# Row maxima sent to the score bank as three bf16 pieces by sixteen small matmuls

## The chip, the cores and the metric

The kernel runs on the 8 NeuronCores of one Trainium2 chip. Each core has TensorE (PE in the profile; PEld is its weight load), VectorE (DVE), ScalarE (ACT), GpSimd (POOL) and the DMA queues of SyncE (SP). The metric is device microseconds of the slowest core. The cores don't exchange data: every core computes the first layer for all 32 sequences, since a routing statistic of that layer needs all tokens, and the rest for its own 4 sequences, which stand first in its inputs.

## The reference, cut to what matters

```python
x = x + L0_attn(layernorm(x), ...)          # 16 heads of 8, softmax(q k^T / sqrt(8)) v
x = x + L0_xattn(layernorm(x), ctx, ...)    # keys and values from ctx
x = x + L0_ffn(layernorm(x), ...)           # 8 experts, top 2, means over all tokens
x = x + L1_attn(layernorm(x), ...)
x = x + L1_xattn(layernorm(x), ctx, ...)
x = x + L1_ffn(layernorm(x), ...)           # quantised linears and a convolution
```

x is (32, 64, 128) in fp32: 32 sequences of 64 tokens. The change lies in the first two lines. Both are attentions over 64 keys with 16 heads of width 8. The softmax is computed with the row maximum taken off: exp((score - max) / sqrt(8)).

## The kernel before

**Items and steps.** The first layer is a software pipeline. An item is 256 tokens (4 sequences); items 0 to 7 are the self-attention of the 8 groups of tokens, items 8 to 15 their cross-attention, so `ITEMS` is 16 and `PAIRS` is 8. A loop over steps i = -3 to 20 is written out on each engine (`pipe_pe`, `pipe_dve`, `pipe_act`, `pipe_pool`), and each engine runs its own list in order, with semaphores between them. In step i TensorE computes the natural scores of item i, the transposed scores of items i-1 and i-2, the values of item i-2 and the projections of item i+2. From step 11 on it also transposes the heads of item i-3, applies the output projection and computes the router's logits.

**Scores twice.** Heads are in 4 groups of 4; group g has its 32 channels in partitions 32g to 32g+31. The natural scores (query in the partition, key along the free dimension; L1566, into `psS`) serve only for the row maximum, by a VectorE reduction over 128x1024 (`pipe_max`, L1419, into `maxes`). The transposed scores (key in the partition; L1595, into `psT`) are what ScalarE takes through Exp (`pipe_exp`, L1721). The maximum has to be taken off them along the other axis. So TensorE transposes `maxes` (L1605, into `psQ`), VectorE copies the result out of PSUM, spread over 4 heads with a sign mask, to `maxwide` (128x512, fp32, L1426), and four matmuls with a 0/1 weight `maxpick` (L1583) write minus the maximum into every element of `psT`, onto which the transposed scores accumulate.

**A block.** `pipe_block(pe, i, half)` does this for two of the four head groups. With half 0 it holds the natural scores of groups 0 and 1 of item i and the transposed scores of groups 2 and 3 of item i-2; with half 1, the natural ones of groups 2 and 3 of item i and the transposed ones of groups 0 and 1 of item i-1. So natural and transposed scores of one block stand on different row groups of the array. All these matmuls use tiles of 32 rows and 64 columns. In fp32 each has two records in the trace. A step has two blocks: block 0, then the values of the first half (L1618), token transposes (L1525), block 1, values of the second half, projections (L1541, L1542, L1553), the transpose of the maxima (L1605).

**The other engines in a step.** VectorE: `maxwide` of item i-1, first maxima, normalisation statistics (ending in `in_vareps`, L1364), second maxima, then `rsum`, `heads` and, for items 0 to 7, the residual add of x and heads (L1451; two SBUF operands); behind them in steps 2 to 9 the weight work of the last layer (`weights_dve`: L966 to L972; `taps_dve`: L978). GpSimd: the key mask `kx` (L1782), the query mask `qx` (L1788), three small normalisation operations, x plus bias (L1796). ScalarE: the first Exp, the heads copy (L1739, from step 11), tokens, the second Exp, the normalisation, the projections' copies, the values' copy.

## Time and profile before

| | |
|---|---|
| median of 3 runs (271.12 to 274.52) | 273.3 us |
| the profiled execution | 274.22 us |
| its span on the slowest core (6) | 272.4 us |
| spans of the 8 cores | 266.7 to 272.4 us |
| PE busy | 238.3 us (87%) |
| PEld busy | 167.5 us (61%) |
| DVE busy | 166.6 us (61%) |
| ACT busy | 134.2 us (49%) |
| POOL busy | 119.1 us (44%) |

The busy share is an average over stages. The pipeline of the first layer runs from about 8 us to 185 us; the expert network, the second layer and the last layer follow, as chains in which one engine works at a time. TensorE's granted clock is 1.0 of 2.4 GHz for most of the pipeline, and half of it in places. A matmul's recorded duration includes its run through the array, so the distance between the starts of two matmuls tells more of the rate than the duration does.

### The profile page before, as it was taken

Reading aid. Unit: us, or ns where it says so; the run is one execution under the profiler, and the core shown is the slowest. Engines: PE = TensorE matmul, PEld = TensorE weight load, DVE = VectorE, ACT = ScalarE, POOL = GpSimd, SP = SyncE. Lnnn points to the kernel's source line nnn. Section 1 sums busy time; section 2 is a strip of 40 time slices with the busy share of each in tenths; the row PEclk is TensorE's granted clock in tenths of the full one; section 3 lists DMA queues with packets and bytes.
Section 4 is the critical chain, followed back from the end, with each engine's and each line's share of the span. In section 5 each row is a group of like instructions: output and inputs, shape, how many; then the busy total and the mean of one; then the engine's idle time right before and its main releaser. Section 6 shows DMA issues by size and latency. Waiting matters only on the chain.

```text
span 272.4 us, 7954 instructions; the slowest of 8 cores (266.7 to 272.4 us)
## 1 busy us (share of the span) xinstructions
PE 238.3 (87%) x3320; PEld 167.5 (61%) x3320; DVE 166.6 (61%) x410; ACT 134.2 (49%) x262; POOL 119.1 (44%) x156
## 2 busy tenths in 40 slices
PE   5579999999997999999999999649879985778892
PEld 3335666767764767768776767528757763546431
DVE  4224468767899579777847542358465732956534
ACT  3343455756654445775575434553435633664042
...
DMA packets 1619, 9.58 MB, mean 35 GB/s; under 512 B 176, under 2 KB 560, under 8 KB 1072
## 3 DMA queue, kind: packets, MB, share of 16 engines
...
## 4 chain that ended last, share of the span: by engine, by line
PE 69%; DVE 12%; issue 7%; ACT 5%; DMA 3%; POOL 2%; POOLq 0%; SPq 0%; DVEq 0%; ACTq 0%
PE psO L1618 11%; PE psT L1595 9%; PE psS L1566 8%; PE psT L1583 7%; PE psK L1541 4%; PE psV L1553 3%; DMA x<-x_tiles 3%; PE psK L1542 3%; PE psS L1031 2%; PE psS L584 2%; PE psK L1525 2%; PE psQ L1657 2%; PE psQ L569 1%; PE psV L1637 1%; PE psS L505 1%
## 5 line engine op out<-in xcount | busy, mean ns | idle before, releaser
L1419 DVE TENSOR_REDUCE maxes<-psS 128x16 f32<-128x1024 f32 x32 | 39.1, 1222 | 19.4 <-PE psS L1566 19.3
L1782 POOL TENSOR_TENSOR kx<-kT,w_A 128x1024 f32<-128x1024 f32 x16 | 32.1, 2004 | 28.9 <-ACT kT L1713 28.9
L1566 PE MATMUL psS<-kx,qT 32*64 32x256 f32 x512 | 39.3, 425 | 1.0 <-DVE maxes L1419 0.8
L1583 PE MATMUL psT<-maxwide,maxpick 32*64 32x512 f32 x256 | 36.1, 635 | 1.6 <-DVE maxwide L1426 1.6
L1595 PE MATMUL psT<-qx,kT 32*64 32x256 f32 x512 | 34.8, 387 | 0.0
L1788 POOL TENSOR_TENSOR qx<-qT,w_A 128x1024 f32<-128x1024 f32 x16 | 30.3, 1895 | 6.5 <-PE psT L1595 5.6
L1721 ACT ACTIVATE shifted<-psT 128x1024 f32<-128x1024 f32 x16 | 16.4, 1024 | 26.7 <-PE psT L1595 26.6
L1595 PEld LDWEIGHTS psT<-qx,kT 32*64 32x64 f32 x512 | 19.7, 135 | 13.1 <-issue 8.1
L1721 ACT ACTIVATE probs<-psT 128x1024 f32<-128x1024 f32 x16 | 16.4, 1024 | 21.4 <-PE psT L1595 21.4
L1566 PEld LDWEIGHTS psS<-kx,qT 32*64 32x64 f32 x512 | 18.3, 143 | 7.4 <-issue 4.6
L1618 PEld LDWEIGHTS psO<-vbd,probs 128*64 128x64 f32 x512 | 17.0, 143 | 5.9 <-issue 5.9
L1380 ACT ACTIVATE xn<-x,in_shift,in_rstd 128x128 f32<-128x128 f32 x32 | 13.9, 483 | 12.0 <-POOL in_shift L1373 8.0
L1618 PEld LDWEIGHTS psO<-vbd,shifted 128*64 128x64 f32 x512 | 16.2, 138 | 4.9 <-issue 4.9
L1618 PE MATMUL psO<-vbd,probs 128*64 128x18 f32 x512 | 18.6, 216 | 0.0
L1370 POOL TENSOR_TENSOR c_rstd<-c_vareps,minus_half 128x2 f32<-128x2 f32 x8 | 5.5, 693 | 28.7 <-DVE c_vareps L1364 28.5
L1618 PE MATMUL psO<-vbd,shifted 128*64 128x18 f32 x512 | 17.8, 212 | 0.0
L1370 POOL TENSOR_TENSOR in_rstd<-in_vareps,minus_half 128x2 f32<-128x2 f32 x16 | 11.2, 699 | 14.4 <-DVE in_vareps L1362 9.4
L1426 DVE TENSOR_TENSOR maxwide<-psQ,w_A 128x512 f32<-128x512 f32 x16 | 11.0, 688 | 9.5 <-PE psQ L1605 8.0
L327 PE MATMUL psK<-ones 128*128 128x256 bf16 x94 | 13.4, 274 | 2.8 <-DVE esums L717 1.4
L307 POOL TENSOR_TENSOR rstd<-vareps,minus_half 128x2 f32<-128x2 f32 x3 | 2.1, 697 | 29.6 <-DVE vareps L301 29.6
L1732 ACT ACTIVATE vbd<-psV 64x256 f32<-64x256 f32 x32 | 12.7, 396 | 2.0 <-PE psV L1553 1.6
L1457 DVE TENSOR_TENSOR logits<-psQ,w_C 128x16 f32<-128x16 f32 x8 | 1.4, 175 | 18.8 <-PE psQ L1657 18.8
...
## 6 DMA issues: line engine op xcount, KB each, us to landing
...
w_C<-weights_C SPq DMA_DIRECT2D x1, 1256.0 KB, 19.8
...
```

The source lines that it names most:

```text
L327: nc.tensor.matmul(bank[:, 0:2 * P], halves[:, 0:P], halves, start=True, stop=True)
L1370: nc.gpsimd.tensor_tensor(b.rstd[:], b.vareps[:], minus_half[:], ALU.pow).then_inc(n.rstd.sem, 1)
L1380: nc.scalar.activation(b.xn[:, a, :], src(a), ACT.Identity, bias=b.shift[:, a, :], scale=b.rstd[:, a, :]).then_inc(n.normed.sem, 1)
L1419: nc.vector.tensor_reduce(maxes[:, k % 2, 2 * half:2 * half + 2, 0:2 * HG], psSS[:, :].rearrange("p (g r m) -> p g r m", g=2, m=S), AX.X, ...
L1566: last = nc.tensor.matmul(psS[g % 2][o:o + 64, (b // 2) * 256:(b // 2) * 256 + 256], qT4[rows_of(g), k % 4, batch(b)], kx2[rows_of(g), k % ...
L1583: nc.tensor.matmul(psT[g % 2][64 * e:64 * e + 64, :], maxpick[rows_of(g), e, :], maxwide[rows_of(g), m % 2, :], start=True, stop=False)
L1595: last = nc.tensor.matmul(psT[g % 2][64 * e:64 * e + 64, n * 256:n * 256 + 256], kT4[rows_of(g), m % 4, batch(b)], qx2[rows_of(g), m % 2, ...
L1618: last = nc.tensor.matmul(psO[64 * n:64 * n + 64, head * 2 * VW:(head + 1) * 2 * VW], ring[:, g, n * 256 + h * S:n * 256 + h * S + S], vbd ...
L1721: nc.scalar.activation(probsTring[k % 2][:, 2 * half:2 * half + 2, :].rearrange("p g n -> p (g n)"), psTT[:, :], ACT.Exp, scale=DH ** -0.5 ...
L1732: nc.scalar.activation(vbd3[r, k % 3, :, :, e, 0:DH], psV[r, 0:2 * D].rearrange("p (t h d) -> p t h d", t=2, d=DH), ACT.Copy).then_inc(t.v ...
L1782: nc.gpsimd.tensor_tensor(kx2[:, k % 2, :, :], bc(kT4[:, k % 4, :], 1, HG), bc(w("headmask"), 2, TOK), ALU.mult).then_inc(t.kx.sem, 1)
L1788: nc.gpsimd.tensor_tensor(qx2[:, k % 2, :, :], bc(qT4[:, k % 4, :], 1, HG), bc(w("headmask"), 2, TOK), ALU.mult).then_inc(t.qx.sem, 1)
```

## The change

1. `maxwide` (128x512, fp32) and `maxpick` go. `pipe_max_parts` on VectorE, behind the second maxima of an item, splits each maximum: the upper 16 bits of the fp32 number are read as a bf16 number, and the rest (maximum minus that) is written beside it in `maxes`, twice. Slots 0 to 7, 8 to 15 and 16 to 23 of each group then hold three numbers whose upper halves sum to the maximum.
2. The transpose reads only the upper halves: 128x128 in bf16 with a bf16 identity. It now waits for the second subtraction (`t.parts`).
3. VectorE copies the transposed pieces out of PSUM as they are (`pipe_max_copy`, 128x128, bf16, `maxT`).
4. In a block, 16 matmuls (4 heads, 2 key halves, 2 groups) with the constant `maxsel` (-1 at the three pieces of one head) and 128 columns of `maxT` write minus the maximum into `psT`.
5. The order within a block: natural scores of the first two batches, the 16 small matmuls, transposed scores n = 0, natural scores of the last two batches, transposed scores n = 1. The wait for the transposed maxima and for Exp stands behind the first natural scores.

```diff
-        maxwide = sb("maxwide", [P, 2, 2 * HG * S])
-        maxpick = sb("maxpick", [P, 2, S])
+        maxT = sb("maxT", [P, 2, P], BF16)
+        maxsel = sb("maxsel", [P, 2 * HG, S], BF16)
...
+        def upper_half(tile):
+
+            return tile.bitcast(BF16).rearrange("p g (s two) -> p g s two", two=2)[:, :, :, 1]
+
+        def pipe_max_parts(dve, k):
+
+            ring = maxes[:, k % 2, :, :]
+            for part in range(2):
+                known, left = ring[:, :, 2 * HG * part:2 * HG * (part + 1)], ring[:, :, 2 * HG * (part + 1):2 * HG * (part + 2)]
+                wait(dve, (t.rowmax, t.parts)[part], 2 * k + 2 - part)
+                nc.vector.tensor_tensor(left, known, upper_half(ring)[:, :, 2 * HG * part:2 * HG * (part + 1)],
+                                        ALU.subtract).then_inc(t.parts.sem, 1)
+
+        def pipe_max_copy(dve, k):
 
             wait(dve, t.max_ps, k + 1)
             wait(dve, t.tsc, 2 * (k - 1))
-            nc.vector.tensor_tensor(maxwide[:, k % 2, :].rearrange("p (t h q) -> p t h q", t=2, h=HG),
-                                    bc(psQ[:, 0:P].rearrange("p (t q) -> p t q", t=2), 2, HG),
-                                    bc(bc(w("maxsign"), 1, 2), 3, S), ALU.mult).then_inc(t.wide.sem, 1)
+            nc.vector.tensor_copy(maxT[:, k % 2, :], psQb[:, 0:P]).then_inc(t.maxT.sem, 1)
...
             if there(i):
                 pipe_max(dve, i, 1)
+                pipe_max_parts(dve, i)
...
+        def subtract_maxima(pe, k, scored):
+
+            for h in range(HG):
+                for e in range(2):
+                    for g in scored:
+                        shift = psT[g % 2][64 * e:64 * e + 64, :].rearrange("p (n h q) -> p n h q", n=2, h=HG)[:, :, h, :]
+                        nc.tensor.matmul(shift, maxsel[rows_of(g), HG * e + h, :],
+                                         maxT[rows_of(g), k % 2, :].rearrange("p (n q) -> p n q", n=2), start=(h == 0), stop=False)
...
-            if there(m):
-                if m == 0:
-                    pe.wait_ge(init.consts.sem, init.consts.at(2))
-                wait(pe, t.wide, m + 1)
-                wait(pe, t.qx, m + 1)
-                wait(pe, t.exp, 2 * m + over)
-                for e in range(2):
-                    for g in scored:
-                        nc.tensor.matmul(psT[g % 2][64 * e:64 * e + 64, :], maxpick[rows_of(g), e, :], maxwide[rows_of(g), m % 2, :],
-                                         start=True, stop=False)
...
-                natural_scores(pe, i, [(g, b) for b in range(PB) for g in (2 * half, 2 * half + 1)]).then_inc(t.nat.sem, 1)
+                natural_scores(pe, i, [(g, b) for b in range(2) for g in fresh])
             if there(m):
...
+                wait(pe, t.maxT, m + 1)
+                wait(pe, t.qx, m + 1)
+                wait(pe, t.exp, 2 * m + over)
+                subtract_maxima(pe, m, scored)
+                transposed_scores(pe, m, scored, 0)
+            if there(i):
+                natural_scores(pe, i, [(g, b) for b in range(2, PB) for g in fresh]).then_inc(t.nat.sem, 1)
+            if there(m):
+                transposed_scores(pe, m, scored, 1).then_inc(t.tsc.sem, 1)
...
-            nc.tensor.transpose(psQ[:, 0:P], maxes[:, k % 2, :, :].rearrange("p g s -> p (g s)"), ident).then_inc(t.max_ps.sem, 1)
+            nc.tensor.transpose(psQb[:, 0:P], upper_half(maxes[:, k % 2, :, :]), identb[:]).then_inc(t.max_ps.sem, 1)
```

TensorE's list in an ordinary step of the self-attention, before: the token transposes, block 1 (spreading, natural scores, transposed scores) and the values of the second half.

```order
L1525 MATMUL psK<-w_A,xn 128x128 x2
L1583 MATMUL psT<-maxwide,maxpick 64x512 x4
L1566 MATMUL psS<-kx,qT 64x256 x8
L1595 MATMUL psT<-qx,kT 64x256 x8
L1618 MATMUL psO<-vbd,probs 64x18 x16
```

The same place with the change (L1539 are the token transposes, L1580 the natural and L1589 the transposed scores, L1599 the new small matmuls, L1644 the values).

```order
L1539 MATMUL psK<-w_A,xn 128x128 x2
L1580 MATMUL psS<-kx,qT 64x256 x4
L1599 MATMUL psT<-maxT,maxsel 64x2x64 x16
L1589 MATMUL psT<-qx,kT 64x256 x4
L1580 MATMUL psS<-kx,qT 64x256 x4
L1589 MATMUL psT<-qx,kT 64x256 x4
L1644 MATMUL psO<-vbd,probs 64x18 x16
```

The spreading has moved behind the first half of the natural scores, and the two kinds of scores alternate in groups of four.

VectorE's list, before, from the statistics of a step to the first maxima of the next.

```order
L1362 TENSOR_SCALAR in_vareps<-in_mv 128x2
L1419 TENSOR_REDUCE maxes<-psS 128x2x8
L1435 RECIPROCAL rsum<-psO 128x32
L1439 TENSOR_TENSOR heads<-psO,rsum 128x256
L1451 TENSOR_TENSOR x<-heads,x 128x256
L1426 TENSOR_TENSOR maxwide<-psQ,w_A 128x512
L1419 TENSOR_REDUCE maxes<-psS 128x2x8
```

The same place with the change.

```order
L1363 TENSOR_SCALAR in_vareps<-in_mv 128x2
L1421 TENSOR_REDUCE maxes<-psS 128x2x8
L1434 TENSOR_TENSOR maxes<-maxes 128x4x8 x2
L1448 RECIPROCAL rsum<-psO 128x32
L1452 TENSOR_TENSOR heads<-psO,rsum 128x256
L1464 TENSOR_TENSOR x<-heads,x 128x256
L1441 COPY maxT<-psQ 128x128
L1421 TENSOR_REDUCE maxes<-psS 128x2x8
```

Two subtractions (L1434) stand between the second maxima and `rsum`, and a copy (L1441) stands where the spreading product stood.

## Rows read from the trace of the kernel before

**Rows 1.** Page, costliest groups (line, engine, names, shapes, count | busy, mean ns | idle).

```profile
L1583 PE MATMUL psT<-maxwide,maxpick 32*64 32x512 f32 x256 | 36.1, 635 | 1.6 <-DVE maxwide L1426 1.6
...
L1426 DVE TENSOR_TENSOR maxwide<-psQ,w_A 128x512 f32<-128x512 f32 x16 | 11.0, 688 | 9.5 <-PE psQ L1605 8.0
```

**Rows 2.** Busy time by stretch: steps 5 and 8 (then granted clock, DMA share, GB/s).

```profile
58.70:66.53 7.83, 7.83 (x157) 5.63 (x156) 5.92 (x14) 4.62 (x9) 4.80 (x6) 1.00 0.01 2
...
82.38:95.06 12.68, 10.91 (x157) 7.43 (x156) 9.58 (x16) 5.22 (x12) 6.02 (x7) 0.77 0.01 1
```

**Rows 3.** TensorE's waits, 16 to 172 us: total, times, longest.

```profile
PE psT L1583 <- DVE maxwide L1426: 1.6, 1, 1.6
PE psS L1566 <- DVE maxes L1419: 0.8, 1, 0.8
PE psV L1553 <- DVE wmean L954: 0.3, 1, 0.3
```

**Rows 4.** Timeline, TensorE, block 0 of step 14 (start us, us, engine, line, names).

```profile
138.43 0.66 PE L1583 MATMUL psT<-maxwide,maxpick 32*64 32x512 f32 x4
138.46 0.66 PE L1566 MATMUL psS<-kx,qT 32*64 32x256 f32 x8
138.91 0.61 PE L1583 MATMUL psT<-maxwide,maxpick 32*64 32x512 f32 x4
...
139.34 1.04 PE L1595 MATMUL psT<-qx,kT 32*64 32x256 f32 x16
```

**Rows 5.** Timeline, TensorE: short matmuls one behind the other, two places.

```profile
131.40 1.11 PE L1618 MATMUL psO<-vbd,shifted 128*64 128x18 f32 x32
...
266.00 0.40 PE L1063 MATMUL psT<-identb,hi 128*128 128x128 bf16 x4 [0.67 <-DVE hi L1056]
```

**Rows 6.** Groups of VectorE by shape, the whole span.

```profile
L1470 DVE CAST identb<-w_A 128x128 bf16<-128x128 f32 x1 | 0.2, 227 | 1.9 <-DMA w_A<-weights_A 1.9
...
L742 DVE TENSOR_TENSOR recipz<-recipz 128x32 f32<-128x32 f32 x1 | 0.2, 191 | 0.0
```

**Rows 7.** Timeline, step 5: VectorE, GpSimd and TensorE's block 1.

```profile
59.98 1.23 DVE L1419 TENSOR_REDUCE maxes<-psS 128x16 f32<-128x1024 f32 x1 [0.49 <-PE psS L1566]
...
62.02 0.66 PE L1566 MATMUL psS<-kx,qT 32*64 32x256 f32 x8
...
63.28 1.23 DVE L1419 TENSOR_REDUCE maxes<-psS 128x16 f32<-128x1024 f32 x1 [0.53 <-PE psS L1566]
...
63.91 0.63 POOL L1796 TENSOR_TENSOR x<-x,w_A 128x256 f32<-128x256 f32 x1
...
65.03 0.36 DVE L1435 RECIPROCAL rsum<-psO 128x32 f32<-128x32 f32 x1 [0.53 <-PE psO L1618]
...
65.95 0.42 DVE L1451 TENSOR_TENSOR x<-heads,x 128x256 f32<-128x256 f32 x1
...
66.63 2.09 POOL L1782 TENSOR_TENSOR kx<-kT,w_A 128x1024 f32<-128x1024 f32 x1 [2.09 <-ACT kT L1713]
```

**Rows 8.** Timeline, VectorE beside GpSimd's key mask, starts of steps 10 and 13.

```profile
103.09 1.75 DVE L978 TENSOR_TENSOR taps<-w_F 128x1536 f32<-128x1536 f32 x1
...
103.43 3.17 POOL L1782 TENSOR_TENSOR kx<-kT,w_A 128x1024 f32<-128x1024 f32 x1 [1.99 <-ACT kT L1713]
...
129.25 2.17 POOL L1782 TENSOR_TENSOR kx<-kT,w_A 128x1024 f32<-128x1024 f32 x1 [1.81 <-ACT kT L1713]
...
129.59 1.86 DVE L515 TENSOR_TENSOR biasprod<-w_D 128x16 f32<-128x16 f32 x1
```

**Rows 9.** Timeline, VectorE: weight work at the start of step 7.

```profile
74.58 2.06 DVE L969 TENSOR_SCALAR w_F<-w_F,wmean 128x512 f32<-128x512 f32 x1
```

**Rows 10.** Timeline, step 14: ScalarE, and TensorE's output projection.

```profile
140.46 1.02 ACT L1721 ACTIVATE probs<-psT 128x1024 f32<-128x1024 f32 x1
141.38 0.47 ACT L1739 ACTIVATE headsT<-psV,w_B 128x256 f32<-128x256 f32 x1
...
142.00 0.61 PE L1637 MATMUL psV<-w_B,headsT 128*128 128x128 f32 x4
```

38 lines of the change are left out of this document (20 added, 18 removed).

## The prediction

> **What bounds the kernel now.** I read the costliest groups first. The group L1583, whose four matmuls spread the row maxima over the score bank, holds 36.1 us of TensorE; 256 records are 8 per block, so there are 32 blocks [rows 1]. The busy times by step come next. In an ordinary step (58.70 to 66.53) TensorE is busy 7.83 of 7.83 us, VectorE 5.92, ScalarE 4.62, GpSimd 4.80: TensorE sets the pace. Step 8 (82.38 to 95.06) is different: 12.68 us long, TensorE busy 10.91, granted clock 0.77 [rows 2]. TensorE's waits give the reason: in all the steps it waits three times for another engine, each time VectorE, and the longest (1.6 us) is for `maxwide` in step 8 [rows 3]. So TensorE bounds nearly everything up to 172 us, and VectorE takes over where the weight work of the last layer is put into its queue. Behind 172 us nothing is touched.
>
> Inside one block I read the timeline of TensorE. The four spread matmuls run at once, on two row groups and two column halves, in two passes: 138.43 and 138.91. The transposed scores, on the same tiles of the array, start at 139.34. The natural scores use the other row groups and run beside the spreading (from 138.46). So the chain that sets the block is 0.91 us of spreading (139.34 - 138.43), then the transposed scores, 1.04 us [rows 4].
>
> **The change, part by part.**
>
> *Spread matmuls.* Four fp32 ones of 512 columns go, 16 bf16 ones of 128 columns come: four rounds on each of the same four tiles. The trace has no such mixture, so I bound it. Whole-array bf16 pairs of load and matmul with 128 columns: four in 0.40 us, each 0.22 long, so (0.40 - 0.22) / 3 = 0.06 us per pair. The value matmuls, alternating over two column halves: 32 records in 1.11 us, 0.035 us each [rows 5]. If the four tiles overlap as the rows of the block show, four rounds cost 4 x 0.06 = 0.24 us; if pairs can only be started every 0.035 us, 16 x 0.035 = 0.56; if nothing overlaps, 16 x 0.06 = 0.96. The four spread matmuls of before started together [rows 4], so I lean to the low end and take 0.29 (0.24 and a little for the first load). The saving is **s = 0.91 - 0.29 = 0.62 us per block**, with 0.35 (overlap half used) and -0.05 (none) as the other ends. The Trainium skill, TensorE: Matmul & The Clock Gate, section Back-to-back issue gap, gives about 81 ns for each load and matmul pair with 128 columns in a sustained stream. By that figure, an estimate, 16 in a row would cost 1.30 us, and the block would lose 0.39 us; its later section on packing has tiles overlap, as our rows do.
>
> *Interleaving.* The natural chain starts with its first two batches and needs about 0.95 us; it runs beside the other row groups wherever it stands, so I cost it at nothing. But the natural matmuls now stand ahead of the waits for `maxT` and `exp`, and the spreading stands behind the natural ones' wait for VectorE's maxima. Where VectorE is late, the spreading no longer fills that wait.
>
> *VectorE.* `maxwide` goes: 0.69 x 16 [rows 1]. A copy of 128x128 comes, nearest a 128x128 cast at 0.23, and two subtractions of 32 elements, nearest 128x32 at 0.19 each, 0.22 with the gap to the next [rows 6]. Per step: -0.69 + 0.23 + 0.44 = about 0. VectorE gets no shorter, while TensorE's step falls from 7.83 to 7.83 - 2 x 0.62 = 6.6. The two subtractions stand ahead of `rsum`. In step 5 the second maxima end at 64.51, `rsum` waits till 65.03 [rows 7]: that gap of 0.52 hides 0.44 today. It is gone when TensorE's values arrive 0.62 earlier.
>
> *The shared port.* A subtraction reads two SBUF operands, which `maxwide` (one from PSUM) did not. In the trace such an instruction stands still while GpSimd works: `biasprod`, 16 elements from two SBUF operands, took 1.86 us beside a `kx` mask of 129.25 to 131.42 [rows 8]. The Trainium skill, SBUF — State Buffer, section Who interferes with whom, says a Vector instruction with two SBUF inputs and a GpSimd instruction that reads SBUF shut each other out for a whole instruction; by that rule, the trace agrees. Now the order in steps 2 to 9. Measured from the start M of the second maxima (63.28), GpSimd's x plus bias runs M+0.63 to M+1.26, the residual add of x and heads starts at M+2.67, `kx` at M+3.35 [rows 7]. With the change `kx` comes at M+2.73 (the block is 0.62 shorter), and x plus bias, held by GpSimd's own queue since `qx`, moves to M+1.25. There it meets the subtractions, which want to start just then. If they wait for it: 1.88 + 0.44 + 0.92 (from `rsum` 65.03 to the residual 65.95) = M+3.24, behind `kx`, so the residual stands till M+4.6, and the next first maxima start at M+5.3 in place of M+3.9 (59.98 + 7.83 - 63.28 = 4.53, less 0.62). They have 0.2 us of slack (61.21 to 62.02, less 0.62), so TensorE waits about 1.2 us and the whole gain of the step is gone. If they get through first, the residual starts at M+2.61 and wins by 0.1. After a late step the order turns in VectorE's favour again, so I take half and half.
>
> *The weight work.* L969 (2.06 us, mostly a wait for `kx`) and its like in steps 6 to 8, and `taps` (1.75 us, two SBUF operands) in step 9 [rows 8, 9], stand behind the residual. `taps` starts at 103.09, before `kx` today; with `kx` 0.62 earlier it falls behind it and ends some 2 us later, beyond what TensorE has to spare.
>
> *ScalarE, steps 11 to 16.* In step 14 the chain `exp` 140.46, `headsT` copy 141.38 to 141.85, out projection 142.00 has hardly a gap, and ScalarE had no idle time ahead of that `exp`: it came straight from its normalisation of the step before [rows 10]. A first block that ends earlier gains nothing there; the second one keeps its 0.62.
>
> **The sum.** Step 1 (slow clock, waits on the maxima) 0.4; step 2, 0.9; steps 3 and 5, 0.75 each (1.24, or near 0.2); step 4, 0.1 (its wait for `wmean`, 0.3 today [rows 3], grows by what TensorE gains and the subtractions add); steps 6 to 8, -0.7 (VectorE-bound; +0.6, then about 0.3 and 1.0 lost to the longer queue and to spreading that no longer fills the wait); step 9, 0.9; step 10, -1.0 (+1.0 against 2 for `taps`); the second blocks of steps 11 to 16 give 6 x 0.62 = 3.7; their first blocks and the one of step 17 give 0.6, 0.2, 0.2, 0, 0.3, 0.3 and 0.6 = 2.2. Together 8.0 us, out of 19.8 (32 x 0.62) that leave TensorE. The profiled execution took 274.2 us, 0.9 above the median of the three runs (273.3): 274.2 - 8.0 = 266.2, and I say **266**.
>
> **Rivals.**
> - *The port does not bite.* The subtractions slip in ahead of GpSimd. Then steps 2, 3, 5 and 9 give 1.2 each, steps 6 to 8 about 0, step 10 gives 0.85: 12.6 in all, **261 to 262 us**. For it: the race is won or lost by 0.1 us. Against: `biasprod` [rows 8]. 0.20.
> - *Half the overlap*, s = 0.35: about 0.56 of the parts that scale with s: **270 us**. For it: the value matmuls [rows 5]. 0.14.
> - *The clock.* In step 8 TensorE stood for some 2 us and the clock fell to 1.2 GHz (0.77 over the step, [rows 2]): 0.23 x 12.68, doubled, is 5.8 us spent at 1.2 GHz, half of it lost. With the longer waits of steps 8 and 10 it may fall once more or for longer: +3 to 5 us, **270 us**. 0.18.
> - *Nothing moves.* The pairs do not overlap, 0.06 each, 0.96 against 0.91: **274 to 275 us**. 0.04.
> - *Slower.* The 16 pairs follow one another at more than 0.057 us (0.91 / 16), the point from which this decides. An isolated group shows 0.40 / 4 = 0.10 as the ceiling [rows 5]; at the middle, 0.08, a block costs 1.28, 0.37 more, and with about 26 blocks on the path +10: **284 us**. Against: tiles start together [rows 4]. 0.06.
>
> **Chances.** My forecast has 0.38. A measurement of this kernel can tell about 2% from no change. Faster by over 2% (below 267.8): three quarters of 0.38, 0.20 and a little of the clock and half-overlap cases, 0.53; slower by over 2% (above 278.8): 0.06; within 2%: 0.41. The range runs from 260.5, below the case without the port, to 272.5, above the 270 of clock and half overlap; left out are the last two rivals and some of the clock's.
>
> **What would show it.** The gap between the first spread matmul and the first transposed score in a block: 0.3 (mine), 0.55 (half), 0.95 (none). The durations of the subtractions: some at 0.2, some at 0.5 or more beside x plus bias; the residual add at 0.42 or near 2 beside `kx`. Steps 11 to 16 shorter by 0.6 to 1.2 each, steps 7 and 10 no shorter. A second fall of the granted clock before 100 us would make me wrong upwards, subtractions never held downwards.

## The result, and the profile after

The changed kernel takes **280.1 us** (median of 4 runs, 279.62 to 280.51) against 273.3 us for the kernel before: a ratio of 1.0266, 95% interval 1.0198 to 1.0334. It is slower, by 2.7%; whether by more than 2% the interval just leaves open. The forecast was 266 us, in a range to 272.5. The profiled execution took 279.87 us, its slowest core is core 3. The 273.3 us and all ratios in this document are taken over undisturbed executions alone, so a ratio times 274 need not give the median beside it.

The page of the profile (block 1, the clock row of block 2, one line of block 4, two groups of block 5):

```profile
PE 235.7 (85%) x3576; PEld 174.5 (63%) x3576; DVE 167.5 (60%) x442; ACT 134.7 (48%) x262; POOL 120.3 (43%) x156
...
PEclk9757995799968996899669999857979995995796
...
PE 54%; DVE 22%; issue 11%; ACT 7%; DMA 3%; POOL 2%; POOLq 0%; SPq 0%; DVEq 0%; ACTq 0%
...
L1580 PE MATMUL psS<-kx,qT 32*64 32x256 f32 x512 | 48.7, 450 | 11.6 <-DVE maxes L1421 11.6
...
L1599 PE MATMUL psT<-maxT,maxsel 32*64 32x128 bf16 x512 | 14.6, 235 | 0.0
```

The spreading group of [rows 1] (36.1 us) is gone and the small matmuls L1599 hold 14.6. Yet TensorE's busy time fell by only 2.6 us (238.3 before), since more of the rest now runs at half the clock: the mean granted clock of this core is 0.845, and it was 0.908 on the core profiled before. Ahead of the natural scores L1580 stand 11.6 us of idle time, all of it behind VectorE's maxima.

The waits of TensorE on core 3, 16 to 180 us:

```profile
PE psS L1580 <- DVE maxes L1421: 11.6, 7, 3.1
PE psQ L1673 <- issue: 2.1, 1, 2.1
PE psV L1663 <- ACT headsT L1765: 1.9, 1, 1.9
PE psV L1567 <- DVE wmean L955: 0.8, 1, 0.8
```

The line of L1673 is a wait for VectorE too: these are the route tokens of step 13, which need `maxT`, and its copy ends at 133.70, 0.1 us before they start. Before, TensorE waited 1.6 us for `maxwide` and 0.8 for the maxima, once each [rows 3]. The busy times by step, steps 2 to 10 and step 13 (columns as in [rows 2]: stretch, length, busy time and instructions of PE, PEld, DVE, ACT, POOL, granted clock):

```profile
30.54:37.33 6.79, 6.79 (x173) 5.38 (x172) 5.38 (x13) 5.25 (x11) 5.39 (x6) 1.00 0.10 37
37.33:49.47 12.14, 10.04 (x174) 7.74 (x172) 8.30 (x18) 5.36 (x12) 5.88 (x7) 0.67 0.02 4
49.47:58.33 8.86, 8.05 (x175) 6.07 (x174) 5.10 (x15) 5.02 (x9) 6.17 (x7) 0.87 0.01 2
58.33:65.04 6.71, 6.71 (x174) 5.28 (x172) 4.63 (x14) 4.58 (x9) 4.46 (x6) 1.00 0.02 5
65.04:72.96 7.92, 6.81 (x173) 5.34 (x172) 6.93 (x17) 4.72 (x11) 5.73 (x6) 1.00 0.01 2
72.96:86.03 13.07, 9.97 (x173) 7.73 (x171) 10.57 (x20) 5.15 (x11) 5.95 (x7) 0.74 0.01 1
86.03:92.75 6.72, 6.72 (x173) 5.29 (x172) 4.63 (x14) 4.42 (x10) 5.22 (x6) 1.00 0.03 6
92.75:100.64 7.89, 6.78 (x174) 5.31 (x172) 6.93 (x16) 4.72 (x11) 5.73 (x6) 1.00 0.01 2
100.64:112.55 11.91, 9.61 (x174) 7.35 (x172) 8.18 (x15) 5.17 (x12) 7.35 (x7) 0.74 0.01 3
...
128.87:143.42 14.55, 12.45 (x185) 10.01 (x184) 9.75 (x19) 6.04 (x13) 6.55 (x7) 0.67 0.01 2
```

An undisturbed step is now 6.71 us against 7.83: the block did get shorter. But four steps (3, 7, 10, 13) take 11.9 to 14.6 us, where before there was one long step [rows 2]. Each long step is made of a wait of 2 to 3 us and a stretch at the lower level of the clock (1.2 GHz; 0.67 over steps 3 and 13 as a mean). The busy time gives the size of the clock's part: in step 3 TensorE is busy 10.04 us for the same work that takes 6.7 to 6.8 at full clock, so 3.3 of the 5.4 us that the step is too long are the clock, 2.1 the wait. The low level lasts into step 4 (0.87), which is busy some 0.9 us longer for it: the same step takes 7.10 us busy in run 15 below.

What is late in step 3, VectorE's and then GpSimd's timeline:

```profile
36.03 0.74 DVE L1434 TENSOR_TENSOR maxes<-maxes 128x32 f32<-128x32 f32 x2
...
37.08 0.42 DVE L1452 TENSOR_TENSOR heads<-psO,rsum 128x256 f32<-128x256 f32 x1
37.60 2.06 DVE L1464 TENSOR_TENSOR x<-heads,x 128x256 f32<-128x256 f32 x1
...
40.91 1.21 DVE L1421 TENSOR_REDUCE maxes<-psS 128x16 f32<-128x1024 f32 x1
```

```profile
35.86 0.64 POOL L1822 TENSOR_TENSOR x<-x,w_A 128x256 f32<-128x256 f32 x1
37.49 1.89 POOL L1808 TENSOR_TENSOR kx<-kT,w_A 128x1024 f32<-128x1024 f32 x1 [0.99 <-ACT kT L1739]
```

The first subtraction meets x plus bias (0.74 us for the two, 0.42 where nothing is in the way). The residual add then starts 0.11 us behind `kx` and takes 2.06 us in place of 0.42. Behind it stand two sums of the last layer's weights (L949, L950, 1.2 us together, as in the kernel before), then the copy of `maxT`; the first maxima end at 42.12, and TensorE's next natural matmul starts at 42.26 after 2.10 us idle. In step 7 it is a weight operation, L969, that starts 0.08 us behind `kx`, and L970 behind it stands beside `qx` (2.00 us); TensorE waits 3.1 us:

```profile
73.20 2.12 DVE L969 TENSOR_SCALAR w_F<-w_F 128x512 f32<-128x512 f32 x1
```

```profile
73.12 1.92 POOL L1808 TENSOR_TENSOR kx<-kT,w_A 128x1024 f32<-128x1024 f32 x1 [1.51 <-ACT kT L1739]
```

In steps 10 and 13 it is the same with other operations. Their groups in the kernel before and in the changed one (groups by line, busy time and mean ns):

```profile
L978 DVE TENSOR_TENSOR taps<-w_F 128x1536 f32<-128x1536 f32 x1 | 1.8, 1751 | 0.0
L514 DVE TENSOR_TENSOR biascols<-w_D 128x512 f32<-128x512 f32 x2 | 1.3, 682 | 0.0
```

```profile
L1434 DVE TENSOR_TENSOR maxes<-maxes 128x32 f32<-128x32 f32 x32 | 6.5, 204 | 1.1
L1464 DVE TENSOR_TENSOR x<-heads,x 128x256 f32<-128x256 f32 x8 | 5.0, 630 | 0.8
L979 DVE TENSOR_TENSOR taps<-w_F 128x1536 f32<-128x1536 f32 x1 | 3.4, 3449 | 0.0
L515 DVE TENSOR_TENSOR biascols<-w_D 128x512 f32<-128x512 f32 x2 | 3.0, 1532 | 0.0
```

`taps` doubled from 1.75 to 3.45 us. Of the two `biascols` products the first takes 0.68 us as before, and the second takes 2.38: it starts at 129.40, 0.37 us behind `kx`, where before it started 0.27 us ahead of it (core 3; the 1532 ns are the mean of a short and a long one). The residual, `taps` and `biascols` read two SBUF operands; L969 reads one tensor and stands as well.

The other cores say the same. In step 3 the residual starts 0.11 to 0.17 us behind `kx` on cores 0, 2, 3, 5 and 6, and the step takes 12.1 us there; on cores 1, 4 and 7 it starts ahead, and the step takes 7.0 to 7.1. In step 13 the second `biascols` product is behind `kx` on all eight, and all eight have 13.6 to 14.6 us.

Not all of the distance lies in these steps. The part behind step 15, which the change leaves alone but for the blocks of steps 16 and 17, takes 113.2 to 119.1 us on the eight cores of this one execution. Core 6 is later than core 3 at the end of step 15 (160.5 and 159.0) and ends 4.4 us ahead of it (the rest of cores 3 and 6):

```profile
159.01:278.10 119.09, 98.21 (x980) 70.55 (x979) 61.90 (x174) 51.91 (x104) 23.96 (x36) 0.84 0.01 2
```

```profile
160.50:273.70 113.20, 89.76 (x980) 64.50 (x979) 61.79 (x174) 51.72 (x104) 23.89 (x36) 0.93 0.01 3
```

The instructions are the same; the granted clock is 0.84 on one and 0.93 on the other. In the kernel before this rest took 114.4 to 117.2 us. So the time of the slowest core carries some us that no step of the change accounts for.

### The profile page after: what moved, and what is told of

Same layout as the page of the kernel before. It is cut to its first block, busy times and chain, and to the rows that moved or that the text cites. A ratio compares the mean times of both kernels' runs of the same rounds, so it can differ in the third digit from the quotient of the medians.

```text
span 278.1 us, 8498 instructions; the slowest of 8 cores (269.6 to 278.1 us)
## 1 busy us (share of the span) xinstructions
PE 235.7 (85%) x3576; PEld 174.5 (63%) x3576; DVE 167.5 (60%) x442; ACT 134.7 (48%) x262; POOL 120.3 (43%) x156
## 4 chain that ended last, share of the span: by engine, by line
PE 54%; DVE 22%; issue 11%; ACT 7%; DMA 3%; POOL 2%; POOLq 0%; SPq 0%; DVEq 0%; ACTq 0%
PE psS L1580 9%; PE psO L1644 8%; DVE maxes L1421 7%; PE psT L1589 5%; PE psK L1555 3%; DMA x<-x_tiles 3%; PE psK L1556 2%; PE psV L1567 2%; PE psS L1032 2%; PE psT L1599 2%; PE psQ L1683 2%; PE psV L1663 2%; PE psS L585 2%; PE psK L570 1%; PE psQ L570 1%
## 5 line engine op out<-in xcount | busy, mean ns | idle before, releaser
L1580 PE MATMUL psS<-kx,qT 32*64 32x256 f32 x512 | 48.7, 450 | 11.6 <-DVE maxes L1421 11.6
L1808 POOL TENSOR_TENSOR kx<-kT,w_A 128x1024 f32<-128x1024 f32 x16 | 30.9, 1929 | 31.3 <-ACT kT L1739 31.3
L1589 PE MATMUL psT<-qx,kT 32*64 32x256 f32 x512 | 39.6, 420 | 0.0
L1580 PEld LDWEIGHTS psS<-kx,qT 32*64 32x64 f32 x512 | 24.2, 146 | 21.3 <-issue 15.8
L1814 POOL TENSOR_TENSOR qx<-qT,w_A 128x1024 f32<-128x1024 f32 x16 | 32.9, 2059 | 4.4 <-PE psT L1589 4.2
L1644 PEld LDWEIGHTS psO<-vbd,shifted 128*64 128x64 f32 x512 | 18.5, 154 | 6.0 <-issue 6.0
L1644 PEld LDWEIGHTS psO<-vbd,probs 128*64 128x64 f32 x512 | 17.0, 143 | 6.3 <-issue 6.3
L1644 PE MATMUL psO<-vbd,shifted 128*64 128x18 f32 x512 | 20.2, 224 | 0.0
L1381 ACT ACTIVATE xn<-x,in_shift,in_rstd 128x128 f32<-128x128 f32 x32 | 14.0, 486 | 11.8 <-POOL in_shift L1374 11.7
L1644 PE MATMUL psO<-vbd,probs 128*64 128x18 f32 x512 | 18.6, 216 | 0.0
L1371 POOL TENSOR_TENSOR in_rstd<-in_vareps,minus_half 128x2 f32<-128x2 f32 x16 | 11.2, 699 | 14.9 <-DVE in_vareps L1363 9.7
L1589 PEld LDWEIGHTS psT<-qx,kT 32*64 32x64 f32 x512 | 16.5, 145 | 0.5
L1599 PE MATMUL psT<-maxT,maxsel 32*64 32x128 bf16 x512 | 14.6, 235 | 0.0
L328 PEld LDWEIGHTS psK<-ones 128*128 128x128 bf16 x94 | 8.8, 105 | 5.3 <-DVE esums L718 1.4
## 6 DMA issues: line engine op xcount, KB each, us to landing
context<-ctx_T SPq DMA_DIRECT2D x1, 1024.0 KB, 15.8
```

The costliest lines, as they stand in the source:

```text
L328: nc.tensor.matmul(bank[:, 0:2 * P], halves[:, 0:P], halves, start=True, stop=True)
L1371: nc.gpsimd.tensor_tensor(b.rstd[:], b.vareps[:], minus_half[:], ALU.pow).then_inc(n.rstd.sem, 1)
L1381: nc.scalar.activation(b.xn[:, a, :], src(a), ACT.Identity, bias=b.shift[:, a, :], scale=b.rstd[:, a, :]).then_inc(n.normed.sem, 1)
L1580: last = nc.tensor.matmul(psS[g % 2][o:o + 64, (b // 2) * 256:(b // 2) * 256 + 256], qT4[rows_of(g), k % 4, batch(b)], kx2[rows_of(g), k % ...
L1589: last = nc.tensor.matmul(psT[g % 2][64 * e:64 * e + 64, n * 256:n * 256 + 256], kT4[rows_of(g), k % 4, batch(b)], qx2[rows_of(g), k % 2, ...
L1599: nc.tensor.matmul(shift, maxsel[rows_of(g), HG * e + h, :], maxT[rows_of(g), k % 2, :].rearrange("p (n q) -> p n q", n=2), start=(h == 0) ...
```

## The experiments

Each run is compared with the kernel before on its own chip. "Old" is the block order of before, "new" the interleaved one.

| run | maxima | order | subtractions | VectorE's other work | median us | ratio (95%) |
|---|---|---|---|---|---|---|
| changed kernel | small | new | yes | in place | 280.1 | 1.027 (1.020 to 1.033) |
| 1 | small | old | yes | in place | 280.3 | 1.025 (1.019 to 1.031) |
| 2 | spread | new | no | in place | 281.1 | 1.026 (1.021 to 1.031) |
| 3 | small | new | yes | moved | 268.2 | 0.979 (0.972 to 0.986) |
| 4 | small | new | yes | in place, filler on TensorE | 277.1 | 1.011 (1.007 to 1.016) |
| 5 | spread | old | no | moved | 267.9 | 0.979 (0.972 to 0.986) |
| 6 | small | old | yes | moved | 267.4 | 0.977 (0.970 to 0.984) |
| 7 | small | new | yes | moved, residual in place | 266.9 | 0.978 (0.971 to 0.985) |
| 8 | small | new | yes | moved, weights later | 258.6 | 0.945 (0.938 to 0.953) |
| 9 | spread | old | no | as 8 | 269.4 | 0.973 (0.969 to 0.978) |
| 10 | small | new | yes | as 8, residual in place | 263.7 | 0.955 (0.951 to 0.959) |
| 11 | small | new | yes | as 8, delayed | 275.4 | 0.990 (0.985 to 0.994) |
| 12 | spread | old | no | as 9, delayed | 275.3 | 1.005 (1.003 to 1.007) |
| 13 | small | new | yes | as 10, two residuals moved | 258.8 | 0.948 (0.941 to 0.956) |
| 14 | spread | old | yes, unused | in place | 274.7 | 1.002 (0.999 to 1.005) |
| 15 | small | new | no | in place | 263.1 | 0.962 (0.958 to 0.967) |

### Which part costs: runs 1, 2, 14 and 15

Run 1 puts the block order of before back into the changed kernel:

```diff
-            if there(i):
-                natural_scores(pe, i, [(g, b) for b in range(2) for g in fresh])
             if there(m):
                 subtract_maxima(pe, m, scored)
-                transposed_scores(pe, m, scored, 0)
             if there(i):
-                natural_scores(pe, i, [(g, b) for b in range(2, PB) for g in fresh]).then_inc(t.nat.sem, 1)
+                natural_scores(pe, i, [(g, b) for b in range(PB) for g in fresh]).then_inc(t.nat.sem, 1)
             if there(m):
+                transposed_scores(pe, m, scored, 0)
                 transposed_scores(pe, m, scored, 1).then_inc(t.tsc.sem, 1)
```

> The changed kernel with the three pieces and the 16 small matmuls, but in the block's old order: small matmuls first, then all natural scores, then all transposed scores. Theory A (VectorE comes late in steps 3, 7, 10 and 13, TensorE waits for its maxima, and each wait drops the granted clock): the waits stay, since the order does not touch VectorE's list; 277 to 282 us, about the 280 of the changed kernel, with four falls of the clock. Rival B (the new order is to blame, since the small matmuls no longer fill the wait for the maxima): 272 to 275 us.

Ratio 1.025: nothing comes back, as theory A had it. Run 2 is the reverse, the new order in the kernel before, with its four spreading matmuls where the small ones stand:

> The kernel before (maxwide, four fp32 spreading matmuls) with only the new order in a block: half of the natural scores, spreading, transposed n = 0, other half, transposed n = 1. Theory A: TensorE's work per step is unchanged, so VectorE is not late anywhere new; within 1% of the kernel before, 272 to 276 us, with the one fall of the clock near 85 us. Rival B: clearly slower, 278 us or more.

Ratio 1.026, which is rival B's figure. Taken with run 1 it fits no single culprit: the order costs 7 us in one kernel and nothing in the other. Its wait and its long steps (TensorE's waits 30 to 104 us, then steps 7, 8 and 9, core 3):

```profile
PE psS L1566 <- DVE maxes L1419: 3.7, 2, 2.8
```

```profile
74.67:83.63 8.96, 8.06 (x156) 5.89 (x155) 7.45 (x15) 4.71 (x11) 5.53 (x6) 1.00 0.01 4
83.63:98.47 14.84, 12.03 (x157) 8.54 (x156) 9.56 (x16) 5.22 (x12) 5.93 (x7) 0.72 0.00 1
98.47:107.22 8.75, 8.75 (x157) 5.88 (x156) 5.59 (x13) 4.33 (x9) 5.11 (x6) 0.90 0.01 3
```

In the kernel before, the same core has 8.03, 13.10 and 7.83 us there. In the old order the spreading (1.0 us, twice that at half the clock) needs only `maxwide` and runs while VectorE still works on the maxima; in the new order it stands behind the natural matmuls that wait for them. With VectorE late in steps 7 and 8 the wait grows from 1.6 to 3.7 us, and the time at half clock reaches into step 9. These three steps are 3.6 us of the 7. Another 2.2 us are lost ahead of step 3: the slowest cores begin it at 44.7 to 45.0 us, with 10.25 us at clock 0.50 in step 1, and at 42.3 to 42.8 before. So the order takes away a cover that only a long spreading gives; with 0.24 us of small matmuls in its place there is hardly anything to cover with, which would explain why run 1 gets nothing back.

Run 14 adds only the two subtractions to the kernel before (its spreading ignores the pieces), run 15 takes only them out of the changed kernel:

```diff
             if there(i):
                 pipe_max(dve, i, 1)
+                pipe_max_parts(dve, i)
```

```diff
             if there(i):
                 pipe_max(dve, i, 1)
-                pipe_max_parts(dve, i)
```

> The kernel before, with its spreading and its block order, and the two subtractions of the pieces added behind the second row maxima of each step; the transpose waits for them, and the spreading ignores them. It is VectorE's new work alone, under the long block. If the longer block was the cover (theory A: VectorE has 1.4 us or more to spare under 7.83 us, and the subtractions are 0.4 to 0.9 us), it costs nothing in ordinary steps, and in step 8, which is late already, the subtractions add 0.4 to 0.9 us, with the 1.2 GHz stretch somewhat longer: 274 to 276 us. Rival (theory G: the subtractions, held by GpSimd's port use, are the cause by themselves, whatever the block): long steps appear in 3, 7, 10, 13 as in the changed kernel: 280 us or more.

> The changed kernel without its two subtractions a step: the lower pieces stay at zero, so the maxima are subtracted only to their upper halves (that part of the computation is left out). The block is the short one (6.71 us a step), and VectorE has its work of before, less 0.45 us of the old spreading product. If the lost cover is the cause (theory A): the residual of step 3, the weight operations of steps 7, 8 and 10 and the bias columns of step 13 still come late; long steps remain in at least three of these places, each with a 1.2 GHz stretch: 272 to 278 us. If the subtractions are the cause (theory G): no step is long but step 8: 265 us or less.

Under the long block the subtractions cost nothing (1.002; only the wait of step 8 grows, by 0.5 us); under the short one they cost everything: without them the changed kernel runs at 0.962, below my forecast, with them at 1.027. Neither theory had it: not the load, not the lost cover, but the two together. The end of step 15, as the median of the eight cores, says the same without the part behind it: 153.8 us before, 155.0 in run 14, 141.1 in run 15, 159.1 in the changed kernel. (The small matmuls of run 15 multiply zeros for the lower pieces. That this alone keeps the clock up is not excluded by run 15; run 8 below has the full pieces and clock 1.00 in steps 3 to 10.) Steps 3, 8, 10 and 13 of run 15 on core 3:

```profile
37.80:44.59 6.79, 6.79 (x174) 5.36 (x172) 6.43 (x15) 5.18 (x11) 5.39 (x6) 1.00 0.03 7
...
73.28:86.26 12.98, 10.03 (x173) 7.73 (x171) 9.13 (x16) 5.16 (x11) 5.96 (x7) 0.66 0.01 3
93.54:100.48 6.94, 6.78 (x174) 5.31 (x172) 6.83 (x12) 4.04 (x9) 6.60 (x6) 1.00 0.01 2
116.99:125.45 8.46, 8.36 (x186) 6.60 (x184) 7.01 (x16) 5.36 (x13) 5.92 (x6) 1.00 0.01 4
```

Steps 3, 10 and 13 take 6.79, 6.94 and 8.46 us in place of 12.14, 11.91 and 14.55. Only step 8 is long on this core, as it was before the change. The timeline at the end of step 9 of run 15 shows how near it is (two rows of VectorE, one of GpSimd):

```profile
93.02 0.42 DVE L1463 TENSOR_TENSOR x<-heads,x 128x256 f32<-128x256 f32 x1
93.36 1.75 DVE L979 TENSOR_TENSOR taps<-w_F 128x1536 f32<-128x1536 f32 x1
93.70 3.16 POOL L1806 TENSOR_TENSOR kx<-kT,w_A 128x1024 f32<-128x1024 f32 x1 [1.47 <-ACT kT L1737]
```

`taps` starts 0.34 us before `kx` and it is `kx` that stands (3.16 us in place of 1.89). Two subtractions are 0.42 us. With them `taps` starts 0.11 us behind `kx` (100.91 and 100.80 in the changed kernel) and it is VectorE that stands. The step is decided by that order, not by the 0.42 us. In the other three places the order turns in the same way: in run 15 the residual of step 3 starts 0.61 us ahead of `kx` (37.52 and 38.13), L969 0.33 ahead (65.28 and 65.61), and both `biascols` products take 1.28 us together.

### Curing it: runs 3, 5, 6 and 7

Run 3 moves VectorE's work of the changed kernel; run 5 does the same to the kernel before, as its control; run 6 is run 3 in the old order; run 7 is run 3 with the early residual left behind the heads:

```diff
             if there(i):
                 pipe_max(dve, i, 0)
+            if there(i - 3) and not second(i - 3):
+                pipe_residual(dve, i - 3)
...
                 pipe_heads(dve, i - 2)
-                if not second(i - 2):
-                    pipe_residual(dve, i - 2)
...
-            if 5 <= i < 9:
+            if 5 <= i < 11:
                 weights_dve(dve, i - 5)
-            if i == 9:
-                taps_dve(dve)
-            if i == PAIRS + 4:
+            if i == ITEMS:
                 dve_bias_columns(dve)
+                nc.vector.tensor_copy(selmat[:], w("C_sel", E8)).then_inc(c.selmat.sem, 1)
+            if i == ITEMS + 1:
+                taps_dve(dve)
```

> The changed kernel with work moved in VectorE's list: the residual add of x and heads stands behind the first maxima of the next step, the weight operations go one to a step (steps 5 to 10), the bias columns, the selection cast and the taps go to steps 16 and 17. Nothing is left out. Theory A: the waits in steps 7, 10 and 13 and their clock falls go, ordinary steps take 6.7 us; 260 to 267 us. Rival C (fewer columns and bf16 in place of fp32 drop the clock by themselves): the clock goes on falling and the time stays at 276 us or more.

> The kernel before, untouched in what it computes and in its block order, with the same VectorE work moved as in the run with moved work (the early residual behind the first maxima of the next step, the weight operations one to a step in steps 5 to 10, bias columns and the cast of the selection to step 16, the taps to step 17). It is the control for that run (268.15 us, with the new maxima). Before lost about 5.3 us in step 8 (13.10 us against 7.83) to one late VectorE and the 1.2 GHz stretch behind it, and 0.2 in step 7. If late VectorE is all that the move cures, this gives 273.3 - 5 = 268 us and the shorter blocks are worth nothing even with it cured (theory D: the steps are then bound by VectorE at 7.8 us and the shorter block has nothing to shorten). If the shorter blocks are worth what they measure where nothing is late (theory A: 6.8 against 7.83 us in steps 2 to 7, 8 us in all, less what VectorE keeps), this stays at 270 to 273 us, since the moved residual and weights cost before as much as they bring, and the difference to 268.15 is the change's own.

> The moved work with the pieces and small matmuls, but with the block order of before (subtractions of the maxima, then all natural scores, then all transposed ones). What the interleaving is worth once VectorE is seldom late. Theory F (the old order lets the subtraction of the maxima, 0.24 us, and nothing else run in the wait for the row maxima; in the new one the first natural half releases the exponentials earlier by nothing): the two orders are equal, 267 to 269 us. Rival: the interleaving delays the natural scores' end, on which VectorE's next maxima wait, by about 0.3 us a block (8 transposed matmuls run ahead of the second half); with VectorE at its limit in steps 8 to 10 (7.84 us) the old order then gains up to 0.3 us in each of those steps and two blocks of others, 265 to 267 us.

> The changed kernel with only the weight operations, bias columns, cast and taps moved; the early residual stays behind the heads, where the port is taken by GpSimd's kx. Tells the residual's share (step 3 took 12.14 us of 6.8 with a residual of 2.06 us, then 2.10 us of wait and a 1.2 GHz stretch) from the weights' share (steps 7, 10, 13 took 13.1, 11.9, 14.6 us). If the residual's wait matters by itself (theory A, port part): step 3 stays long at 12 us and the time is 268.15 + 5 = 272 to 274 us. If the weights alone were the cause of every late maximum: 268 to 269 us.

Runs 3 and 5 have the same ratio, 0.979; run 3 misses my 260 to 267 us, and run 5 is where theory D has it. So late VectorE is what the changed kernel lost by, and yet with this arrangement the shorter block gains nothing. Step 8 of run 3 on core 3 shows one reason (9 and 10 are like it):

```profile
86.66:94.50 7.84, 6.79 (x174) 5.32 (x172) 7.63 (x16) 4.83 (x11) 5.66 (x6) 1.00 0.01 2
```

VectorE is busy 7.63 of 7.84 us: it is the bound now, at the length that TensorE had before. The other reason is that every core of run 3 still has one or two steps of 10.4 to 11.2 us at a granted clock of 0.54 to 0.73 (among steps 5, 6, 9 and 10), and no core of run 5 has one. Run 6 (0.977) says that in the whole time the order is worth nothing either way, though by another split: steps 8 to 10 take 7.66 us and step 11 takes 9.9, in place of 7.84 and 8.0 to 8.3. Run 7 (0.978) came out below both of its forecasts. It says that the weight work is the larger part and the residual's place changes nothing here: on four cores step 3 is still 12 us, on the others it is not, and they lose elsewhere (9.6 to 11.4 us in step 5).

### The version that wins: runs 8, 9, 10 and 13

Run 8 puts the six weight operations into steps 11 to 16, where ScalarE and the routing set the step, and takes the wait for `wmean` away:

```diff
-            if 5 <= i < 11:
-                weights_dve(dve, i - 5)
+            if 11 <= i < 17:
+                weights_dve(dve, i - 11)
...
-            nc.tensor.matmul(psV[:, 2 * P - 2:2 * P], ones[:], wsum[:], start=True, stop=True).then_inc(f.wsum_ps.sem, 1)
-            pe.wait_ge(f.wstep.sem, f.wstep.at(1))
+            nc.tensor.matmul(psO[:, 510:512], ones[:], wsum[:], start=True, stop=True).then_inc(f.wsum_ps.sem, 1)
```

> The moved work once more, with the six weight operations put into steps 11 to 16 (in the run with moved work they stood in 5 to 10), and the sum of the weights' sizes multiplied into a corner of psO in step 4, where the mean is read between the reciprocal and the heads, so that the value projection waits for nothing. In the run with moved work steps 8 to 10 were 7.84 us with VectorE busy 7.6 of them, step 6 10.66 us (a late maximum at 64.65 and a 1.2 GHz stretch), step 4 8.80 with 1.7 us waited for the mean. If VectorE's load is what sets the length of a step now (theory A): steps 4 to 10 fall to 6.8 to 7.4 us each, some 8 us together, of which steps 11 to 16, where ScalarE and the routing already bound, give back 1 to 2: 260 to 263 us. If shorter blocks lower the clock by themselves (theory C: fewer TensorE columns, more bf16), 1.2 GHz stretches appear again in steps 4 to 10 though nothing is late, and the time is 266 us or more.

> The kernel before with all the moves of the run at 258.60 us (early residual ahead, six weight operations in steps 11 to 16, the sum of the weights' sizes in psO): the control that run needs, with the old maxima and block order. With the first set of moves it ran at 267.91 us, and its steps 3 to 10 stood at 7.83 us, 8.47 in step 4, TensorE busy all of each. Theory D (TensorE's own work bounds this kernel once nothing is late): the steps stay at 7.83 us, step 4 loses its 0.6 us of the mean, and the time is 266 to 268 us; the changed kernel is then worth 8 to 9 us in this surrounding. Rival: the weight operations were still late here, and it too falls to 263 us or below.

Run 8 takes 258.6 us, 0.945 (0.938 to 0.953); run 9, the kernel before with the same moves, 0.973 (0.969 to 0.978). Here the change is worth 0.945 / 0.973 = 0.971, some 8 us. With the intervals of both runs it lies between 0.96 and 0.98. It is the size that I had forecast, but in another surrounding and by other terms, so it doesn't confirm the forecast: an ordinary step gains 0.35 us here, and I had 0.75 for steps 3 and 5. A step of each (run 8, run 9):

```profile
82.15:89.63 7.48, 6.88 (x172) 5.40 (x172) 6.56 (x15) 4.73 (x10) 5.48 (x6) 1.00 0.01 3
```

```profile
82.01:89.84 7.83, 7.83 (x160) 5.63 (x160) 6.43 (x12) 4.83 (x11) 5.52 (x6) 1.00 0.01 2
```

Run 9 is bound by TensorE alone, 7.83 of 7.83. Run 8 still waits 0.5 to 0.7 us a step for the pieces, since each residual ahead of them now takes 1.7 us beside GpSimd, and the first subtraction 0.65 to 0.74. Its clock is 1.00 in all of these steps, with the same small bf16 matmuls as the changed kernel: short blocks alone don't lower it.

> The run at 258.60 us with one thing put back: the early residual stands behind the heads again, as in both kernels of this case. There the steps 3 to 12 took 7.47 us each with the transpose of the maxima waiting 0.5 to 0.7 us for the pieces in each, where the changed kernel's undisturbed steps take 6.71. If the residual ahead of the second maxima is what makes the pieces late (theory A: whichever VectorE operation stands ahead of the maxima sets the step), most steps fall to 6.7 to 6.9 us, and step 3 on cores where the residual meets GpSimd's kx takes 12 us as before, with a 1.2 GHz stretch: 254 to 260 us over all. Rival: another limit of 7.4 us stands behind it (ScalarE or GpSimd), and the time is 258 us, step 3 apart.

> The run at 258.60 us and the one at 263.69 us put together: the early residual stands behind the heads (steps of 6.71 to 7.70 us on the undisturbed cores), but for the first two items it stands behind the first maxima of the next step, since in step 3 it met GpSimd's kx on three cores (12.0 us). If each of these readings holds (theory A), no step of 3 to 11 is over 7.8 us on any core, and the time is 254 to 257 us. If the residual of item 2 now meets kx in step 4 instead, a long step of 12 us shows there and the time is 260 to 262 us.

Run 10 has steps of 6.71 and 7.70 us by turns, and a step 3 of 12.0 us at clock 0.72 on three cores (core 3 among them); its slowest core decides, 0.955 and 263.7 us, above my 254 to 260. Run 13 cures step 3 (7.4 us on all cores), but steps of 10.7 to 11.0 us appear (5, 7, 9 or 10) on three of the cores: 0.948, level with run 8. I had expected 254 to 257 us, or 260 to 262 with a long step 4; it is between the two. The race can be lost anywhere along the line, and the slowest of 8 cores finds the place.

### What one late operation costs: runs 4, 11 and 12

Run 4 gives TensorE 20 matmuls on constants ahead of block 1 in steps 3, 7 and 10 and ahead of the route tokens in step 13, so that it does not stand:

```diff
+                if half == 1 and i in (3, 7, 10):
+                    filler(pe, 20)
```

> The changed kernel with 20 matmuls of constant data (224 columns, bf16, into unused PSUM columns) put where TensorE waits for VectorE: ahead of block 1 in steps 3, 7 and 10, and ahead of the router's token transposes in step 13. They take about 1.9 us of a wait of 2 to 3 us. Theory A says what a wait costs is mostly the clock that falls behind it: without falls, some 3 to 4 us less at each of four places; 267 to 273 us. If the waits themselves are the cost, or the clock falls anyway: 279 to 281 us.

The ratio falls from 1.027 to 1.011; 277.1 us lie between theory A's 267 to 273 and the 279 to 281 of its rival. Steps 3, 7, 10 and 13 of core 3 keep the full clock and fall to 8.78, 9.80, 8.99 and 10.31 us; but 2.8 us of wait (for `wmean`) appear in step 4, and step 8 now takes 13.50 at clock 0.67. Core 3 is the core that ends first; on five of the others step 5 takes 11.7 to 11.9 us at half the clock behind the wait of step 4. The filler removes the clock's part where it stands and not the lateness, which goes on to the next step.

Runs 11 and 12 put the same delay into runs 8 and 9:

```diff
+            if i in (6, 10):
+                for column in range(1 if i == 6 else 2):
+                    nc.vector.tensor_reduce(taps[:, i % 3, column:column + 1], w("F_cw"), AX.X, ALU.add)
             if there(i):
                 pipe_max(dve, i, 1)
```

> The run at 258.60 us with VectorE made late on purpose: one sum over 1536 columns (about 1.65 us, by the row maxima's 1.22 us for 1024) ahead of the second row maxima in step 6, and two of them (3.3 us) in step 10; their results are used nowhere. Measures what a late VectorE costs the changed blocks, waits and clock together. VectorE is idle for about 1.0 us in such a step, so TensorE should wait about 0.7 us in step 6 and 2.3 us in step 10. Theory A (a wait of about 2 us or more is followed by 7 to 10 us at 1.2 GHz, a short one is not): step 6 grows by 0.7 us, step 10 by 2.3 us with a stretch at 1.2 GHz that adds 3 to 5 us: 258.6 + 7 = 264 to 267 us. Without the clock: 261.6 us.

> The same two delays (one sum of 1536 columns in step 6, two in step 10, ahead of the second row maxima) in the kernel before with the same moves. There a step takes 7.83 us, VectorE is idle 1.8 us in it, and the spreading matmuls (1.0 us of work of TensorE's own) stand ahead of the matmuls that wait for the maxima. Theory A (the longer block is the cover): step 6 doesn't grow at all, step 10 waits about 3.3 - 1.8 = 1.5 us, less what the spreading fills: at most 1.5 us and perhaps no stretch at 1.2 GHz: +0 to +3 us on its control. Rival (the block's length doesn't matter, a late VectorE costs each kernel the same): + 6 to 8 us on its control.

Steps 6 and 7, then 10 and 11, of run 11 on core 3:

```profile
61.40:71.53 10.13, 6.89 (x173) 5.41 (x172) 9.21 (x16) 5.96 (x13) 7.37 (x7) 1.00 0.01 2
71.53:82.27 10.74, 10.74 (x173) 8.23 (x172) 6.18 (x16) 4.04 (x8) 3.93 (x6) 0.57 0.01 2
...
97.25:107.51 10.26, 6.97 (x173) 5.44 (x172) 9.33 (x17) 5.86 (x13) 7.38 (x7) 0.99 0.01 2
107.51:116.31 8.80, 8.80 (x178) 6.56 (x177) 6.19 (x22) 3.95 (x8) 4.69 (x8) 0.82 0.01 4
```

The same steps of run 12:

```profile
61.58:69.86 8.28, 8.04 (x160) 5.70 (x159) 7.60 (x13) 5.28 (x11) 5.89 (x7) 1.00 0.01 2
69.86:77.69 7.83, 7.83 (x160) 5.63 (x159) 6.72 (x13) 4.37 (x9) 5.15 (x6) 1.00 0.02 4
...
93.36:103.35 9.99, 8.10 (x161) 5.75 (x164) 9.31 (x14) 5.87 (x12) 7.42 (x7) 1.00 0.01 2
103.35:111.95 8.60, 8.60 (x166) 6.37 (x166) 7.65 (x21) 4.04 (x8) 4.68 (x8) 1.00 0.02 4
```

One sum of 1.75 us costs the changed kernel 10.13 + 10.74 - 7.57 - 7.48 = 5.8 us and the kernel before 0.4. This holds on all eight cores: 0.4 to 0.5 us in run 12, and in run 11 step 7 takes 10.7 us on core 3 and 11.9 on the seven others. Most of it is not the delay: in run 11 the two pieces behind it took 1.91 us together, held by GpSimd, against 0.88 without it, and then came a step at clock 0.57.

Two sums tell less. On core 3 they cost 10.26 + 8.80 - 7.48 - 7.67 = 3.9 us and 2.1. But step 11 was long on some cores of both runs: 13.2 us on two of run 11, 13.4 to 15.8 on three of run 12 (clock 0.51 and 0.62), so there a late VectorE cost the kernel before 7 us and more, long block or not. The whole times of the two runs are the same, 275.4 and 275.3 us, and by the ratios the two delays cost the changed kernel 0.045 and the kernel before 0.032. Both forecasts missed: run 11 was to take 264 to 267 us, and run 12 is nearer to its rival (6 to 8 us on its control) than to theory A (0 to 3). At the end of step 15, as the median of the cores, the delays cost 11.8 us (138.2 to 149.9) in the changed kernel and 4.1 us (145.5 to 149.6) in the kernel before. The long block is cover for a delay of one sum, then, and only in part for one of two. Why the smaller delay costs the changed kernel more than the larger one I did not find out; TensorE waits 3.2 and 3.3 us in the two steps.

## Why the prediction was wrong, point by point

- **The small matmuls: right.** The timeline of a block (changed kernel, core 3) has the first small matmul at 100.67 and the first transposed score at 100.91, 0.24 us against 0.29 forecast:

```profile
100.67 0.41 PE L1599 MATMUL psT<-maxT,maxsel 32*64 32x128 bf16 x16
...
100.91 0.38 PE L1589 MATMUL psT<-qx,kT 32*64 32x256 f32 x2
```

  That is 15 ns a pair. The Trainium skill (TensorE: Matmul & The Clock Gate, Back-to-back issue gap) has about 81 ns for such a pair in a sustained stream, and 1.30 us for 16 is the estimate from it; here four tiles overlap, and the measurement decides. "Nothing moves" and "slower by pairs" fall: the result came out on the slower side for another reason than my rival on that side had.
- **VectorE's own price: right as a sum, and beside the point.** The subtractions took 0.42 us a step (mean 204 ns each), the copy 0.21. I wrote "per step about 0". Run 14 confirms it under the long block; run 15 shows that the same 0.42 us costs 17 us under the short one. The term that failed is what "about 0" leaves out: where the 0.42 us put the operations behind them, ahead of `kx` or behind it.
- **The shared port: the mechanism right, one operation left out and too small a size.** I named the step "M+3.24, behind `kx`" for the residual and priced it at 1.2 us of wait, half and half, and for `taps` "ends some 2 us later". Step 3 came as described: the first subtraction met x plus bias, `kx` stood at M+2.72 (M+2.73 forecast) and the residual behind it, at M+2.83. It was held once on core 3, and the wait was 2.1 us, not 1.2: I had not counted the two weight sums that stand between it and the next maxima. `taps` took 1.7 us longer. I did not price `biascols` in step 13 at all, though `biasprod` right beside it was my example: before, it was through ahead of `kx` (1.28 us for both products), now the second one waits (2.98 for both), and the step is 6.1 us longer than forecast. The Trainium skill (SBUF — State Buffer, Who interferes with whom) says that such an instruction and a GpSimd one shut each other out for a whole instruction; the 0.42 that becomes 2.06 and the 1.75 that becomes 3.45 agree.
- **The clock: the term that was mis-sized most.** I had it as a rival, "it may fall once more or for longer: +3 to 5 us". The sum had nothing for it. I had also written that a second fall before 100 us would make me wrong upwards: it fell three more times on core 3, twice before 100 us. In steps 3, 7, 10 and 13 TensorE is busy 3.3, 3.2, 2.8 and 4.1 us more than in undisturbed steps of their kind (6.7 to 6.8, and 8.35 for step 13), 13.4 us in all and some 1.5 more in the steps right behind them, where the kernel before paid 10.91 - 7.83 = 3.1 in step 8 [rows 2] and at most 1.3 in step 9.
- **The interleaving: costed at nothing, and wrong by itself.** That the spreading no longer fills VectorE's wait had a price in steps 6 to 8 alone, as a part of the 1.3 us lost there. In the kernel before it is worth 7 us (run 2). In the changed kernel it is worth nothing (run 1), since the small matmuls fill nothing in either order.
- **The sum by steps.** Forecast and measured lengths: step 3, 7.83 - 0.75 = 7.1 against 12.1; steps 6 to 8, 28.5 + 0.7 = 29.2 against 27.7; step 10, 7.84 + 1.0 = 8.8 against 11.9; step 13, 9.28 - 0.8 = 8.5 against 14.6. Three steps miss by 5.1, 3.1 and 6.1 us, 14.3 together; steps 6 to 8, where I expected the trouble, came out 1.5 us better, and steps 1 and 2 some 3 us. That 14.3 is about the distance from 266 to 280 is partly chance: the forecast puts the end of step 15 at 148.8 us (155.3, less the 6.5 of my 8.0 us that fall ahead of it), it was measured at 159.0, 10.2 us later, and the other 3.5 us lie in the part behind it, where the clock of this core fell more often than before (0.84 and 0.92 as a mean).
- **A slip in a rival.** For the port that doesn't bite, the terms named add up to 12.0 or 12.1 us with the rest of the sum, not to 12.6; its time would be 262 us.

What remains open: why the subtractions and `kx` fall as they do on each core (the lengths of steps 3 to 10 differ between cores of one execution), after which waits the clock falls and how often it falls behind step 15, and why a delay of one sum costs more than one of two.
